# A cross-attention and quantised feed-forward kernel: transfers, searches and small scale steps in another order

### Which function is being tuned?

```python
def xattn(q, k, v, Wc, bc):            # 16 heads of 16 numbers, 4 groups of keys
    scores = einsum('bghsd,bgtd->bghst', qh, kh) / sqrt(16)
    out = einsum('bghst,bgtd->bghsd', softmax(scores), vh)
    return out.reshape(b, s, 256) @ Wc.T + bc

def ffn(x, W1, b1, W2, b2, s1, s2):
    x_q = fake_quant(x, s1, -8, 7)
    sw1 = max(abs(W1)) / 7;  W1_q = fake_quant(W1, sw1, -8, 7)
    b1_q = fake_quant(b1, s1 * sw1, INT32_MIN, INT32_MAX)
    h_q = fake_quant(relu(x_q @ W1_q.T + b1_q), s2, 0, 15)
    sw2 = max(abs(W2)) / 7;  W2_q = fake_quant(W2, sw2, -8, 7)
    b2_q = fake_quant(b2, s2 * sw2, INT32_MIN, INT32_MAX)
    return h_q @ W2_q.T + b2_q

x = x + xattn(layernorm(x), ctx, ctx, Wc, bc)
x = x + ffn(layernorm(x), W1, b1, W2, b2, s_act1, s_act2)
```

### What does the change do?

The order of the work is changed; what is computed stays the same.

- First maxima: the sync queue issues three of the four transfers of period 0 and ScalarE's queue one (before: two each). The loads of the two activation scales move from ScalarE's queue in period 0 to the sync queue in period 2.
- Searches: the three of period 1 move into period 2, between the two row maxima. In every period the first row maximum goes ahead of a rounding of the feed-forward network (`quantise`).
- Scales of the weights: in period 4 the maximum over rows goes behind the second row maximum, and its copy over 128 columns goes from VectorE to ScalarE; TensorE's second turn goes to period 5, between the scores and the attention product; in period 5 VectorE makes the factors that ScalarE needs behind `divide`, and the other scales at the end of the period.

```diff
--- before.py
+++ after.py
@@ -170,7 +170,8 @@
         UNITS = {p: [p - 11] if 11 <= p <= 14 else [] for p in range(NB)}
 
 
-        SEARCH = {1: [(0, 0), (0, 1), (0, 2)], 2: [(0, 3), (1, 0), (1, 1)], 3: [(1, 2), (1, 3)]}
+
+        SEARCH = {2: [(0, 0), (0, 1), (0, 2), (0, 3), (1, 0), (1, 1)], 3: [(1, 2), (1, 3)]}
         SCALE = {5: [(0, 0), (0, 1), (0, 2)], 6: [(0, 3), (1, 0), (1, 1)], 7: [(1, 2), (1, 3)]}
         IDLES = {0: (0, 2), 1: (0, 3), 2: (2, 2), 3: (2, 1), 4: (2, 0)}
         BIAS = {6: range(0, 4), 7: range(4, 9)}
@@ -255,6 +256,8 @@
                     load_k(2)
                     load_x(5)
                 if p == 2:
+                    sp.dma_start(SA[:, 0:1], s_act1.rearrange("(a n) -> a n", a=1).to_broadcast([128, 1])).then_inc(sa_in, 16)
+                    sp.dma_start(SA[:, 1:2], s_act2.rearrange("(a n) -> a n", a=1).to_broadcast([128, 1])).then_inc(sa_in, 16)
                     load_v(1)
                 if p == 3:
                     load_k(3)
@@ -274,7 +277,7 @@
                 r = b % RING
                 sp.wait_ge(nmt_done, b + 1)
 
-                for q in range(2 if b == 0 else 4):
+                for q in range(3 if b == 0 else 4):
                     sp.dma_start(QT[HD::32, r, :, 32 * q:32 * q + 32], NMT[32 * q:32 * q + G * HG, b % 2, :]).then_inc(nm_row[r], 16)
 
             def store(k):
@@ -466,16 +469,16 @@
             def max_over_rows():
                 dve.wait_ge(amt_done, 1)
                 vec.tensor_reduce(MX1[:, :], P_H[:, 0:128], AX.X, ALU.max).then_inc(mx_done, 1)
-                dve.wait_ge(mx_done, 1)
-                vec.tensor_copy(MXB[:, :], MX1[:, :].to_broadcast([128, 128])).then_inc(mxb_done, 1)
 
             def scales_of_weights():
                 dve.wait_ge(amb_done, 1)
                 dve.wait_ge(scales, 1)
                 small(vec.tensor_reduce(AMAX[:, :], P_H[:, 0:2 * NW].rearrange("p (w c) -> p w c", c=NW), AX.X, ALU.max), 2)
-                vec.reciprocal(SC[:, RMX:RMX + 2], AMAX[:, :]).then_inc(scales, 1)
-                small(vec.tensor_scalar(SC[:, SW:SW + 2], AMAX[:, :], 1.0 / QMAX, 1.0, ALU.mult, ALU.mult), 4)
+                small(vec.reciprocal(SC[:, RMX:RMX + 2], AMAX[:, :]), 3)
                 vec.tensor_scalar(SC[:, RMX:RMX + 2], SC[:, RMX:RMX + 2], QMAX, 1.0, ALU.mult, ALU.mult).then_inc(scales, 1)
+
+            def scales_of_sums():
+                small(vec.tensor_scalar(SC[:, SW:SW + 2], AMAX[:, :], 1.0 / QMAX, 1.0, ALU.mult, ALU.mult), 5)
                 small(vec.tensor_tensor(SC[:, SS:SS + 2], SA[:, :], SC[:, SW:SW + 2], ALU.mult), 6)
                 vec.tensor_tensor(SC[:, CH:CH + 1], SC[:, SS:SS + 1], SC[:, RSA + 1:RSA + 2], ALU.mult).then_inc(scales, 1)
                 vec.reciprocal(SC[:, RSS:RSS + 2], SC[:, SS:SS + 2]).then_inc(scales, 1)
@@ -554,17 +557,20 @@
             FIRST_PAIR = {9: 0, 11: 6}
             LAST_PAIR = {9: 2, 10: 4, 13: 8, 14: 10, 15: 12}
             for p in range(NB):
+                row_max(p, 0)
                 if p in FIRST_PAIR:
                     quantise(FIRST_PAIR[p])
-                row_max(p, 0)
+                if p == 2:
+                    for w, c in SEARCH[p][:3]:
+                        abs_max(w, c)
+                if there(p - 3):
+                    divide(p - 3)
                 if p == 5:
                     scales_of_weights()
-                if there(p - 3):
-                    divide(p - 3)
+                row_max(p, 1)
+                turn_max(p)
                 if p == 4:
                     max_over_rows()
-                row_max(p, 1)
-                turn_max(p)
                 for k in UNITS[p]:
                     result(k)
                 if there(p - 3):
@@ -572,12 +578,14 @@
                     aggr2(p - 3)
                 if p in LAST_PAIR:
                     quantise(LAST_PAIR[p])
-                for w, c in SEARCH.get(p, ()):
+                for w, c in SEARCH.get(p, ())[3 if p == 2 else 0:]:
                     abs_max(w, c)
                 if p == 3:
                     dve.wait_ge(sa_in, 32)
                     vec.tensor_tensor(SC[:, S1SQ:S1SQ + 1], SA[:, 0:1], SA[:, 0:1], ALU.mult).then_inc(square_ready, 1)
                     vec.reciprocal(SC[:, RSA:RSA + 2], SA[:, :]).then_inc(scales, 1)
+                if p == 5:
+                    scales_of_sums()
                 if p == 9:
                     total()
 
@@ -657,7 +665,7 @@
 
             def w_scaled(w, c):
                 if w == c == 0:
-                    act.wait_ge(scales, 5)
+                    act.wait_ge(scales, 4)
                 t = W1R[:, :, c * FW:(c + 1) * FW] if w == 0 else W2R[:, c * SW_:(c + 1) * SW_, :]
                 sc.activation(t, t, ACT.Identity, bias=MAG[:, 0:1],
                               scale=SC[:, RMX + w:RMX + w + 1]).then_inc(wm_done, 1)
@@ -671,12 +679,7 @@
             def first_maxima():
 
                 act.wait_ge(nmt_done, 1)
-                for q in range(2, 4):
-                    act.dma_start(QT[HD::32, 0, :, 32 * q:32 * q + 32], NMT[32 * q:32 * q + G * HG, 0, :]).then_inc(nm_row[0], 16)
-
-            def load_scales():
-                act.dma_start(SA[:, 0:1], s_act1.rearrange("(a n) -> a n", a=1).to_broadcast([128, 1])).then_inc(sa_in, 16)
-                act.dma_start(SA[:, 1:2], s_act2.rearrange("(a n) -> a n", a=1).to_broadcast([128, 1])).then_inc(sa_in, 16)
+                act.dma_start(QT[HD::32, 0, :, 96:128], NMT[96:96 + G * HG, 0, :]).then_inc(nm_row[0], 16)
 
             def load_biases():
                 act.wait_ge(b2_zeroed, 1)
@@ -704,7 +707,6 @@
                     sums1(*SUMS[p])
                 if p == 0:
                     first_maxima()
-                    load_scales()
                 if p == 1:
                     act.dma_start(WCT[:, :, :], wct).then_inc(wct_in, 16)
                 if p in (1, 2):
@@ -713,6 +715,9 @@
                     load_biases()
                 if p in SQUARES:
                     squares1(*SQUARES[p])
+                if p == 4:
+                    act.wait_ge(mx_done, 1)
+                    sc.copy(MXB[:, :], MX1[:, :].to_broadcast([128, 128])).then_inc(mxb_done, 1)
                 for w, c in SCALE.get(p, ()):
                     w_scaled(w, c)
                 for i in HID[p][1]:
@@ -921,6 +926,10 @@
                 zeros(P_PJ)
             for p in range(NB):
                 scores(p, 0)
+                if p == 5:
+
+                    pe.wait_ge(mxb_done, 1)
+                    tr(P_H[:, 0:128], MXB[:, :], IDF[:, :]).then_inc(amb_done, 1)
                 if there(p - 3):
                     attend(p - 3, units_before[p])
                 if p in TURN:
@@ -942,10 +951,6 @@
                 for i in HID[p][1]:
                     hidden(i, p)
                 idle(p, 1)
-                if p == 4:
-
-                    pe.wait_ge(mxb_done, 1)
-                    tr(P_H[:, 0:128], MXB[:, :], IDF[:, :]).then_inc(amb_done, 1)
                 if p == 9:
                     column_sums(p)
```

### Where does the old version spend its time?

One profiled execution on the slowest core, in us unless ns is written; L12 is line 12 of the kernel. 1 busy time (PEld: TensorE's weight loads), 2 busy tenths in 40 slices (PEclk: granted clock), 3 DMA queues, 4 the chain that ended last, 5 costly groups with the idle time before them and its releaser, 6 DMA issues.

```text
span 142.5 us, 3476 instructions
## 1 busy us (share of the span) xinstructions
PE 126.4 (89%) x1180; PEld 79.8 (56%) x1188; DVE 113.5 (80%) x233; ACT 89.0 (62%) x151; POOL 85.1 (60%) x189
## 2 busy tenths in 40 slices
PE   7995989977788899999996999999999999879981
PEld 2473564545455575657465684847544444567750
DVE  4499569998989899798899897999998658754452
ACT  4132775938585889876793465665768574368650
POOL 3571699789896789888888464252628253660000
PEclk9999689999999999999999999999999999999999
DMA  3983795240004000000000011010100101112222
GB/s 106 285 288 104 223 373 188 32 137 24 2 1 138 17 0 7 1 1 2 5 1 1 9 37 34 12 39 0 39 7 4 37 0 37 41 37 74 78 71 74
DMA packets 7927, 9.14 MB, mean 64 GB/s; under 512 B 3171, under 2 KB 5862, under 8 KB 7910
## 3 DMA queue, kind: packets, MB, share of 16 engines
q1 hardware_dynamic: 5560, 6.55, 14.8%
q10 hardware_dynamic: 2350, 2.37, 5.3%
HBM read 6.69 MB, written 2.10 MB: 62 GB/s over the span
## 4 chain that ended last, share of the span: by engine, by line
PE 49%; DVE 26%; issue 8%; ACT 5%; POOL 5%; ACTq 2%; DMA 2%; DVEq 0%; POOLq 0%
DVE NMAX L493 11%; PE P_S L759 8%; PE P_S L764 8%; PE P_PJ L826 7%; PE P_H L860 5%; PE P_AT L870 5%; PE P_AT L813 4%; PE P_S L870 4%; DVE AS L516 3%; PE P_QT L860 2%; DVE AMX L463 2%; PE P_QT L754 2%; ACT YT L646 2%; DVE ON L520 2%; DMA X<-in_x 2%
## 5 line engine op out<-in xcount | busy, mean ns | idle before, releaser
L620 ACT ACTIVATE PR<-P_S 128x1024 f32<-128x1024 f32 x32 | 32.7, 1023 | 19.5 <-PE P_S L764 19.3
L493 DVE TENSOR_REDUCE NMAX<-P_S 128x8 f32<-128x1024 f32 x32 | 38.5, 1209 | 5.9 <-PE P_S L759 5.5
L764 PE MATMUL P_S<-QT,KT 32*128 32x512 f32 x128 | 37.1, 652 | 4.8 <-DVE NMAX L493 4.6
L759 PE MATMUL P_S<-KT,QT 32*128 32x128 f32 x512 | 36.9, 287 | 2.0 <-ACT QT L625 2.0
L759 PEld LDWEIGHTS P_S<-KT,QT 32*128 32x128 f32 x512 | 31.3, 190 | 3.5 <-ACT QT L625 3.5
L655 ACT ACTIVATE HF<-P_H,B,SC 128x512 f32<-128x512 f32 (+1 forms) x24 | 16.9, 706 | 13.4 <-PE P_H L860 13.2
L764 PEld LDWEIGHTS P_S<-QT,KT 32*128 32x128 f32 x128 | 10.2, 186 | 18.7 <-issue 17.5
L375 POOL TENSOR_SCALAR VE<-MV,SC 128x1 f32<-128x1 f32 x16 | 5.8, 363 | 22.9 <-DVE MV L511 22.1
L826 PE MATMUL P_PJ<-WCT,ONT 128*128 128x256 f32 x64 | 17.3, 392 | 2.2 <-DVE ONT L526 1.9
L535 DVE TENSOR_SCALAR HM<-HF 128x1024 f32<-128x1024 f32 (+2 forms) x22 | 11.8, 545 | 8.3 <-ACT HF L655 5.3
L813 PE MATMUL P_AT<-PR,V 128*32 128x512 f32 x128 | 17.0, 604 | 0.1
(11 more groups left out here) (114 smaller groups left out, 206.0 us busy)
## 6 DMA issues: line engine op xcount, KB each, us to landing
out_x<-X SPq DMA_DIRECT2D x16, 128.0 KB, 1.8
X<-in_x SPq DMA_DIRECT2D x3, 512.0 KB, 5.8
W1R<-in_w1t ACTq DMA_DIRECT2D x2, 512.0 KB, 5.5
W2R<-in_w2t ACTq DMA_DIRECT2D x2, 512.0 KB, 5.2
QT<-NMT SPq DMA_DIRECT2D x62, 2.0 KB
V<-in_v SPq DMA_DIRECT2D x2, 256.0 KB, 4.1
KT<-in_kt SPq DMA_DIRECT2D x1, 512.0 KB, 3.9
V<-in_v SPq DMA_DIRECT2D x1, 512.0 KB, 5.1
```

The costliest lines, as they stand in the source:

```text
L493: vec.tensor_reduce(NMAX[:, b % 2, 2 * HG * j:2 * HG * (j + 1)].rearrange("p (g h) -> p g h", h=HG), P_S[:, 2 * j:2 * j + 2, :].rearrange( ...
L620: sc.activation(PR[:, b % 2, 2 * j:2 * j + 2, :], P_S[:, 2 * j:2 * j + 2, :], ACT.Exp).then_inc(pr_done, 1)
L759: return mm(P_S[:, g, hh * S:(hh + 1) * S], QT[rows, b % RING, hh, :], KT[rows, b, :], start=True, stop=True, tile_position=(32 * g, 0))
L764: return mm(P_S[:, g, :], KT[rows, b, :], QT[rows, b % RING, :, :].rearrange("p h s -> p (h s)"), start=True, stop=True, tile_position=(32 ...
```

### How fast was the old version?

| | |
|---|---|
| time, median of 3 runs | 145.94 us (144.14 to 146.62) |
| profiled execution, own time | 144.39 us |
| its span | 142.5 us |
| TensorE, matmul busy | 126.4 us (89%) |
| VectorE busy | 113.5 us (80%) |
| ScalarE busy | 89.0 us (62%) |
| GpSimd busy | 85.1 us (60%) |
| chain that ended last | TensorE 49%, VectorE 26%, issue 8%, ScalarE 5%, GpSimd 5% |

### What happened to the run time?

New time over old: 1.011, so slower.

| | before | changed |
|---|---|---|
| time, median | 145.26 us (4 runs) | 146.16 us (4 runs) |
| ratio to before | | 1.011, 95% interval 1.006 to 1.016 |
| profiled execution, own time | 144.39 us | 146.40 us |
| its span | 142.5 us | 143.8 us |

The account below looks back on a forecast made before the run. ScalarE's late transfer list was taken to pace the start, with nearly always busy GpSimd limiting what arrives. Of about 2 us won (1.7 to 2.1, plus 0.2), 1.5 reach the end: 145.94 - 1.5 = 144.4 us, range 142.7 to 146.1.

Parts of the forecast that it names:

- ScalarE's late copy sets period 2: Period 2: ScalarE's copy of turned queries starts about 1.6 us earlier, near 11.8; second maxima 1.7 to 2.1 us earlier.
- These microseconds go on to the next periods: After period 2: not all of the 2 us won arrives, but about 1.5 us reach the end.
- The later bias row makes GpSimd the limit: From period 1: GpSimd, nearly always busy, starts later behind the bias row; only reserve before the first turn is 1.37 us.
- Part of the low clock may come back: Period 2's late scores ran at mean granted clock 0.66 after TensorE idled; a shorter gap may recover part, no size given.
- The scales win 0.2 us: Periods 4 and 5: about 0.5 us off VectorE's path, partly offset by waiting on TensorE's second turn; counted as 0.2 us.
- The way to the other side: Period 5: turn before attention product holds VectorE over a microsecond, later bias row holds GpSimd: 147 us; slower had chance 0.04.

Follow-up runs that it names:

- the start alone: The kernel before with only the changes of periods 0 to 2: 145.56 us against 145.44 us of before, ratio 0.9967.
- the later parts alone: The changed kernel with all edits of periods 0 to 2 undone, no idle products added: 146.47 us, 1.0105 of the kernel before.
- the same filled kernel: The changed kernel with 10 idle products of zeros in place of 2 in period 2: 145.16 us, 0.9991 of before; again, 145.29 us, 0.9999.

### Why was the prediction wrong?

I forecast 144.4 us, 1.5 us less than the 145.94 us known then; it became 146.16 us, 0.9 us more than the 145.26 us beside it, and 1.6 us more in a second run beside the kernel before. The main cause: the microseconds won in period 2 are worth nothing, because period 3 is gated by small transfers that land about 10 us after the first turned maxima in both orders, and behind that the later parts of the change won nothing and lost some tenths. With the clock held up by idle products in both kernels, period 2 ends 1.45 us sooner (7.97 against 9.42 us after the first turned maxima), the transfers release TensorE at 10.10 against 9.87 us, and period 3 ends at 16.06 against 15.50; the whole is then 145.29 against 144.00 us, 1.29 us more, and the two traces, counted from the first turned maxima, part by 1.32 us. That sum is 0.56 by period 3, 0.30 in periods 4 to 6, 0.06 in 7 and 8, 0.52 in period 9, less 0.23 in 10 to 12 and 0.07 in 13 to 15, and 0.18 behind them. Of the 0.56 by period 3, however, 0.47 also stood between the kernel before and one in which only the later parts were changed (both again with idle products), whose instructions up to there are the same; so that much comes and goes between executions.

The trace of the kernel before held the sign: a weight load and the scores behind it, which had waited for those transfers too.

```profile
20.47 0.29 PEld L764 LDWEIGHTS P_S<-QT,KT 32*128 32x128 f32 x3 [0.85 <-DMA QT<-NMT]
20.50 0.70 PE L764 MATMUL P_S<-QT,KT 32*128 32x512 f32 x2 [0.39 <-DVE NMAX L493]
```

- **ScalarE's late copy sets period 2: right.** The copy came 1.67 us sooner, the second maxima of period 2 2.47 us sooner, more than the 1.7 to 2.1 that I gave, since the granted clock stayed at 1.00 there; with idle products holding it at 1.00 in both kernels, 1.45 us remain, counted from the first turned maxima.
- **These microseconds go on to the next periods: wrong, and the step that failed.** I followed the chain that ended last in the kernel before and did not ask what would end TensorE's wait next. The transfers of the maxima of period 1 stand in the sync queue behind a 512 KB load issued 0.58 us ahead of them, and land at 20.34 us in the changed kernel; before, the same scores began at 20.50. With that load issued behind the transfers TensorE's wait fell from 2.70 to 0.39 us; then ScalarE waited for the load, and period 3 ended at 15.82 us after the first turned maxima, hardly sooner.
- **The later bias row makes GpSimd the limit: half right.** The row landed later (GpSimd began its sums at 16.92, not 15.45), but its reserve ahead of the first turn remained: it waited 1.48 us for the rounded weights, 1.37 before.
- **Part of the low clock may come back: not to be counted on.** The idle stretch moved from period 2 to period 3, and in one profiled execution of the changed kernel the fall with it: 0.75 in 22 to 27 us, the attention product 1.94 us, not 1.06. In a second one the clock stayed at 1.00 there. I then took this fall for the loss. It is not: idle products in the wait made the changed kernel 1.1% faster and the kernel before 0.9%, and left 1.29 us between them.
- **The scales win 0.2 us: nothing.** Period 4 took 6.63 us, not 7.51, but period 6 took 6.61, not 5.79, because the scales put off to the end of period 5 met GpSimd's casts (0.54 and 0.53 us for operations of 0.17 and 0.15) and stand in front of the first maxima of period 6. Periods 4 to 6 together took 20.03 us, 20.04 before.
- **The roundings behind the first maxima: left out of my sum.** Period 9 grew from 6.91 to 7.42 us; with the old order it took 6.92 again. Half of it comes back by period 12.
- **The way to the other side:** I named TensorE's second turn in front of the attention product, with over a microsecond. VectorE waited 0.57 us there, inside a period that took as long as before.

What stays open is how the loss divides. With idle products in all, the kernel with only the later parts changed took 144.44 us: these parts cost 0.44 us by the times (0.52 us in the trace behind period 3), and the start costs the other 0.85. Without idle products the start alone makes no difference (0.9967, 0.9921 to 1.0012) and the later parts alone cost 1.05% (0.42 to 1.69). Of the start's 0.85 us, 0.33 lie behind the first turned maxima in the traces, and 0.47 ahead of them (10.49 against 10.02 us), where the order is the same in both. There the first four transposes of TensorE took 1.01 us in the one trace and 0.63 in the other. They took 0.99 to 1.06 us in four of the seven traces with the changed start and 0.60 to 0.63 in three, one of them of the same filled kernel, and 0.63 to 0.67 us in the four with the old start; whether the order brings this about is not shown.

### What carries over to other kernels?

Before a wait is taken away, look for the next release of the same engine one period on, and ask whether its time follows the engine or a queue: here four transfers of 2 KB behind a 512 KB load in one queue released their reader 0.77 us after the load's own, 7.2 us after they were issued. A gap in which an engine waits may be holding small work for nothing; moved out of it, a step has to be priced in its new place, with what the other engines do beside it (0.54 us for 0.17 here). Compare changes with the granted clock held the same in both, since one stretch of low clock is as large as the effects that are sought; and set spans beside times, since part of a difference may lie outside the span.

### What did the runs show of the hardware?

A few idle products in a wait of 1.5 us, on an engine that had nothing to do there, made the kernel before 0.93% faster (144.00 against 145.48 us). At most half of this is in the span (median 142.1 against 142.8 us), and goes with the granted clock: it stayed at 1.00, the level of 2.4 GHz, where it had been 0.66, or 0.79 and then 0.53, close to the level of 1.2 GHz, in another kernel with the same instructions up to there. In 21 executions of the kernel before on one chip the median span was 142.25 us at a mean clock of 0.995 or 1.00, 142.7 us at 0.985 and 0.986, and 144.15 us at 0.971 to 0.976.

The rest lies between time and span. The time was 1.8 to 1.9 us above the span in each of the 46 executions of kernels with added idle products, and 1.8 to 3.1 us in the 117 others, 86 of them over 2.5. No run shows why; it is as much as the effects here.

The fall of the clock was not certain: behind waits of 2.40 to 2.70 us it came in two profiled executions (0.75 and 0.53 in 22 to 27 us) and not in a third (1.00).

The steps of the trace were steadier than the times in the later periods: periods 7 to 15 together took 59.02 to 59.09 us in the seven traces with the changed order of the roundings, and 58.75 to 59.03 us in the four with the old one.
